# Recommendation tower: zeroing and first fills of R moved to ScalarE, group 1's fills to VectorE, two look-up pairs fewer

### Which function is being tuned?

```python
e = stack([tbl_f[ids[:, f]] for f in range(26)], axis=1)        # (512, 26, 32)
x1 = einsum('bik,bjk,hij->bhk', e,  e, W1) + b1[None, :, None]  # W1 (128, 26, 26)
x2 = einsum('bik,bjk,hij->bhk', x1, e, W2) + b2[None, :, None]  # W2 (128, 128, 26)
z = sum(concatenate([x1, x2], axis=1), axis=-1)                 # (512, 256)
h = concatenate([z, dense_ctx], axis=1)                         # (512, 272)
h = maximum(h @ W_top1 + b_top1, 0)                             # 512 wide
h = maximum(h @ W_top2 + b_top2, 0)                             # 256 wide
y = h @ W_top3                                                  # (512, 1)
```

### Which lines change?

ScalarE zeroes R by a copy of a zero column, at its very start, in place of VectorE's memset ahead of `one_hot`. Its fill of part 0 of group 0 moves ahead of the copy-out of the fifth weight block; parts 1 and 2 stay behind the last. Group 1's R is written by VectorE as in groups 2 and 3. The context weight comes by one DMA of a tiled input instead of eight, and its split is in two halves, on both sides of `mixed_terms(0)`. The pairs (2, 13, 17) and (3, 18, 22) are no longer looked up, so that four fields are gathered instead, and group 1's first look-up stands after block 5 and not 7.

```diff
-OH_AT = ((7, 11, 11), (3, 5, 11), (3, 5, 11, 11))
+OH_AT = ((5, 11, 11), (3, 5), (3, 5, 11))
 OH_PAIRS = ((0, 13, 17), (0, 18, 22),
             (1, 3, 5), (1, 13, 17), (1, 18, 22),
-            (2, 3, 5), (2, 8, 10), (2, 13, 17),
-            (3, 3, 5), (3, 8, 10), (3, 13, 17), (3, 18, 22))
+            (2, 3, 5), (2, 8, 10),
+            (3, 3, 5), (3, 8, 10), (3, 13, 17))
-R_ACT = (0, 1)
+R_ACT = (0,)
...
-            for s in range(SLOTS):
-                sp.dma_start(wt1c_in[s * CTX:(s + 1) * CTX, :], a["W_top1"][2 * P:2 * P + CTX, :]).then_inc(wt1c_loaded, 16)
+            sp.dma_start(wt1c_in[:, :], a["ctx_rows"]).then_inc(wt1c_loaded, 16)
...
+            dve.memset(zero[:, :], 0.0).then_inc(zero_made, 1)
             dve.memset(ctx_x[:, :, :, :], 0.0).then_inc(ctx_split, 1)
...
-                if g == G - 2 and part == 0:
+                if g == len(R_ACT) and part == 0:
                     dve.wait_ge(sample_mask, 2)
...
-            dve.memset(R[:, :, :, :], 0.0).then_inc(zeroed, 1)
             one_hot()
+            split_wt1c_high()
             mixed_terms(0)
-            split_wt1c()
+            split_wt1c_low()
             mixed_terms(1)
...
+            act.wait_ge(zero_made, 1)
+            act.copy(R[:, :, :, :], zero[:, :].unsqueeze(2).unsqueeze(3).to_broadcast([P, NT, 4, NF])).then_inc(zeroed, 1)
...
             for n in range(EARLY, len(pre)):
+                if n == at[("v_in", 0, 4)]:
+                    fill_r(0, 0)
                 take_out(n)
-            for part in range(len(PARTS)):
-                fill_r(0, part)
+            fill_r(0, 1)
+            fill_r(0, 2)
             for n in range(TB):
                 copy_block(0, n)
-            fill_r(1, 0)
             z_copy(0, (1, 0))
```

More of the change, by code:

```diff
@@ L109, in build @@
         sample_of = sb("sample_of", [P, 4])
+        zero = sb("zero", [P, 1])
         idx = sb("idx", [P, G, NF], I32)
@@ L194, in build @@
         w1x_copied = sem("w1x_copied")
+        zero_made = sem("zero_made")
         zeroed = sem("zeroed")
@@ L590, in build_b, with split_wt1c_high @@
                 products(1, across).then_inc(pairs, 1)
[L592 to L596, removed]
+            mid, lo, low = slice(P // 2, 3 * P // 4), slice(3 * P // 4, P), slice(P // 2, P)
+            def split_wt1c_high():
+                dve.wait_ge(wt1c_loaded, 16)
                 dve.tensor_copy(wt1c[:, :], wt1c_in[:, :]).then_inc(wt1c_split, 1)
@@ L599, in split_wt1c, with split_wt1c_low @@
                 dve.tensor_tensor(wt1c_rest[0][low, :], wt1c_in[low, :], wt1c[low, :], ALU.subtract).then_inc(wt1c_split, 1)
+            def split_wt1c_low():
                 dve.wait_ge(wt1c_split, 2)
@@ L987 @@
 _INS = (["dense_ctx", "ids"] + [f"tbl_{f}" for f in range(NF)]
-        + ["W_top1", "b_top1", "W_top2", "b_top2", "W_top3", "L0_rec_W1", "L0_rec_b1", "L0_rec_W2", "L0_rec_b2", "octet_ids", "place_ids"])
+        + ["W_top1", "b_top1", "W_top2", "b_top2", "W_top3", "L0_rec_W1", "L0_rec_b1", "L0_rec_W2", "L0_rec_b2", "octet_ids", "place_ids", "ctx_rows"])
 def kernel(**inputs):
@@ L1001 @@
     inputs["place_ids"] = _np.transpose(picked, (2, 0, 1))
+    inputs["ctx_rows"] = _np.tile(_np.asarray(inputs["W_top1"])[2 * P:2 * P + CTX], (SLOTS, 1))
     nc = _bacc.Bacc("TRN2", target_bir_lowering=False, num_devices=1)
```

### Where does the old version spend its time?

One profiled execution on the slowest core, in us unless ns is written; L12 is line 12 of the kernel. 1 busy time (PEld: TensorE's weight loads), 2 busy tenths in 40 slices (PEclk: granted clock), 3 DMA queues, 4 the chain that ended last, 5 costly groups with the idle time before them and its releaser, 6 DMA issues.

```text
span 153.6 us, 5416 instructions
## 1 busy us (share of the span) xinstructions
PE 141.7 (92%) x2331; PEld 128.6 (84%) x2331; DVE 103.3 (67%) x339; ACT 70.6 (46%) x176; POOL 78.7 (51%) x88
## 2 busy tenths in 40 slices
PE   6999995899984999995899999999999999999994
PEld 6979953677874889995797999998999999899992
DVE  6868999999991069999326999944999994000000
ACT  1129950324396779019335920355660055690042
POOL 3777777877777777777777777773000000000000
PEclk9999999999999999999789999999999999999999
DMA  6986434951110142200001421110212000032000
GB/s 113 380 185 159 129 131 147 250 145 50 17 15 13 17 78 61 49 13 17 9 17 17 84 72 28 15 17 9 46 35 70 0 0 4 4 74 68 4 0 1
DMA packets 8810, 9.76 MB, mean 64 GB/s; under 512 B 2961, under 2 KB 7791, under 8 KB 8481
## 3 DMA queue, kind: packets, MB, share of 16 engines
q1 hardware_dynamic: 5678, 8.07, 17.7%
q0 software_dynamic: 2560, 1.32, 6.5%
q10 hardware_dynamic: 548, 0.04, 0.2%
HBM read 8.37 MB, written 1.04 MB: 61 GB/s over the span
## 4 chain that ended last, share of the span: by engine, by line
PE 66%; DVE 22%; DMA 5%; issue 4%; ACT 1%; SPq 1%; DVEq 0%
PE h2y L755 11%; PE ring L711 8%; PE ring L690 6%; PE h2y L760 6%; PE ring L739 5%; PE h2y L809 5%; DMA w<-in_L_rec_W 5%; DVE l L562 5%; PE ring L719 4%; PE ring L712 4%; PE ring L677 4%; DVE emb L523 2%; PE ring L720 2%; PE ring L635 2%; DVE r L608 2%
## 5 line engine op out<-in xcount | busy, mean ns | idle before, releaser
L358 POOL DMA_INDIRECT emb<-in_tbl,idx x80 | 77.9, 973 | 25.7 <-issue 24.1
L755 PE MATMUL h2y<-t_in,v_in 128*128 128x128 f32 x208 | 24.0, 275 | 0.0
L755 PEld LDWEIGHTS h2y<-t_in,v_in 128*128 128x128 f32 x208 | 23.8, 192 | 0.2
L711 PE MATMUL ring<-r,l 64*64 64x52 f32 x512 | 18.8, 224 | 4.8 <-issue 4.6
L711 PEld LDWEIGHTS ring<-r,l 64*64 64x64 f32 x512 | 17.0, 138 | 7.4 <-issue 6.5
L918 ACT COPY t_in<-ring 128x416 f32<-128x416 f32 x32 | 15.2, 529 | 13.2 <-PE ring L712 11.8
L519 DVE TENSOR_TENSOR ctx_x<-ring,mask 128x512 f32<-128x512 f32 x10 | 6.9, 686 | 18.4 <-PE ring L739 18.2
L712 PE MATMUL ring<-r,l 64*64 64x52 f32 x512 | 19.0, 224 | 0.3 <-issue 0.3
L712 PEld LDWEIGHTS ring<-r,l 64*64 64x64 f32 x512 | 17.0, 138 | 0.0
L562 DVE TENSOR_TENSOR l<-sg_b,l 128x192 f32<-128x192 f32 (+5 forms) x72 | 16.1, 298 | 0.1
L562 DVE TENSOR_TENSOR l<-sg_a,l 128x192 f32<-128x192 f32 (+5 forms) x72 | 15.7, 297 | 0.0
(11 more groups left out here) (142 smaller groups left out, 240.2 us busy)
## 6 DMA issues: line engine op xcount, KB each, us to landing
w2t<-in_L_rec_W SPq DMA_DIRECT2D x1, 1664.0 KB, 7.2
emb<-in_tbl,idx POOLq DMA_INDIRECT x80, 2.5
octet<-in_octet_ids SPq DMA_DIRECT2D x1, 1250.0 KB
wt<-in_W_top SPq DMA_DIRECT2D x2, 512.0 KB, 8.8
small_tbl<-in_tbl SPq DMA_DIRECT2D x8, 125.0 KB
gram_scratch<-t_in SPq DMA_DIRECT2D x4, 169.0 KB
gram<-gram_scratch SPq DMA_DIRECT2D x4, 126.0 KB
w<-in_L_rec_W SPq DMA_DIRECT2D x1, 338.0 KB, 7.9
```

The lines of the kernel that those rows point to most:

```text
L358: pool.indirect_dma_start(out=emb[:, g, f * K:(f + 1) * K], out_offset=None, in_=a[f"tbl_{f}"][:, :], in_offset=bass.IndirectOffsetOnAxis( ...
L711: pe.matmul(banks[h][0:HALF, s], l[r, t, 0:HALF], fields, start=True, stop=True)
L755: last = pe.matmul(z2p, v_in[:, j, :], t_in[:, j, :], start=(start and j == 0), stop=(stop and j == NF - 1))
```

### How fast was the old version?

| | |
|---|---|
| time, median of 3 (lowest to highest) | 156.27 us (155.42 to 156.29) |
| the profiled execution: time, span | 155.39 us, 153.6 us |
| granted TensorE clock, mean | 0.989 |
| TensorE busy | 141.7 us (92%) |
| VectorE busy | 103.3 us (67%) |
| ScalarE busy | 70.6 us (46%) |
| GpSimd busy | 78.7 us (51%), 80 gathers, 1.3 us apart |
| TensorE, first product of groups 0, 1, 2, 3 | 48.33, 73.53, 100.11, 127.18 us |
| VectorE, one fill of R of parts 0, 1, 2 (L554) | 1.88, 1.61, 0.42 us |

### What happened to the run time?

The edit saved 4.5% of the run time.

The changed kernel takes 148.78 us (median of 4, 148.63 to 149.68) against 156.28 us (median of 4, 155.42 to 157.88) of the kernel before: ratio 0.955, 95% interval 0.949 to 0.961. Some executions of a kernel fall in a slower state, over 1.5% above its fastest one, so every ratio here is taken over the other, fast executions alone and can differ from the quotient of the two medians. The profiled executions fell from a span of 153.6 to 146.9 us, 6.7 us less; that of the kernel before was the fastest of its four (155.42 us), so the gain of the medians, 7.5 us, is 0.8 us larger.

A forecast was written before the change was run, and what follows sets the result against it. The prediction took TensorE as the bound (92% busy), losing time in three waits. Its terms, −2.1 −1.9 −0.8 −2.1, summed to −6.9 us, so 149.4 us, range 147.8 to 151.8.

The forecast's parts named there:

- Zeroing on ScalarE: Before the first product with the mixed terms: ScalarE zeroes R instead of VectorE, TensorE's 2.11 us wait goes, −2.1 us.
- the gathers as close: Gathered fields land just before VectorE wants them: 86.1 against 86.8 us in group 2, about 114.5 against 116.7 us last.
- Group 0's fills in the gaps: Before group 0's products: four of ScalarE's twelve fills run in weight-copy gaps, −2.1 us less perhaps 0.2, summed as −1.9.
- Group 1's R on VectorE: Before group 1's products: VectorE writes R instead of ScalarE, start near 68.5 us, another −0.8 us or so.
- Two look-ups fewer: On TensorE: two look-ups fall away at 1.06 us each, −2.1 us; VectorE also loses 3.5 us of picking.
- the steps up to group 1: The terms at the mixed terms, group 0's start and group 1's start: −2.1, −1.9 and −0.8 us.

### Why was the prediction right on the whole, and where not?

Forecast were 149.4 us, in a range of 147.8 to 151.8; measured were 148.78 us. The main cause of the gain is that TensorE, which sets the end, lost most of three waits and two look-ups. The waits ahead of the mixed terms, of group 0 and of group 1 were 2.11, 2.40 and 2.24 us and are 1.06, 0.26 and 0.66 us, and each look-up left out had been 1.06 us of its time. In the profiled executions the first product of the mixed terms came 1.3 us earlier, group 0 gained 1.6 us more, group 1 0.8, group 2 2.2 and group 3 0.8, 6.7 us in all.

Four parts were undone alone in the changed kernel. With R zeroed by VectorE again the kernel took 151.58 us (ratio to the kernel before 0.971 in place of 0.955), with group 1's fills on ScalarE again 151.45 us (0.968), with all twelve pairs 151.64 us (0.969), with group 0's fills behind the last copy again 152.03 us (0.970). These losses add up to 11.6 us against a gain of 7.5, so they are not independent. In the traces with group 1's fills on ScalarE and with group 0's fills last the clock also fell again, and with twelve pairs there was a new wait of 0.7 us. That is not a full account of the excess.

- **Zeroing on ScalarE, forecast −2.1 us: mis-sized, −1.3 us.** The prediction let VectorE go straight on to the mixed terms and said that splitting the context weight in two moves no work. It moves a wait: the early half reads a load of 256 KB that lands 8.4 us after its issue, and VectorE stood 2.49 us for it. With the split put back whole behind the first mixed terms, TensorE had no wait there at all (24.95 us for 26.07). The zeroing took ScalarE 2.96 us, where 3.5 was forecast from 1.04 ns per element of a copy; that copy's row gives 529 ns for 416 elements, which is 1.27 ns. Nothing hung on it, since ScalarE had nothing else to do until 9.4 us.
- **That miss cost nothing in the end.** With the split put back whole the kernel took 148.85 us, ratio 0.953 and not measurably other than 0.955: groups 0 and 1 started 1.2 and 1.3 us earlier, and then VectorE waited 2.60 us for gathered fields of group 2. The prediction named the gathers as close, with landing at 86.1 us and use at 86.8. In the changed kernel they landed at 86.3 us and were used at 86.79 without a wait; with the split whole they were wanted at 85.6 and landed at 88.2.
- **Group 0's fills in the gaps, forecast −1.9 us: right in mechanism, −1.6 us.** The fills behind the last weight copy went from 5.41 to 3.14 us, 2.27 less, where 2.1 was forecast. But the fills ahead of the fifth copy made the chain of weight copies longer: from the first product with the mixed terms to ScalarE's first fill behind the last copy it took 15.49 us before and 16.13 us after. That is 0.64 us, where 0.2 was allowed for; TensorE's visible wait for the late copy was 0.24 us of it. With all fills behind the last copy again, that stretch was 15.49 us, and group 0 started 1.7 us later.
- **Group 1's R on VectorE, forecast −0.8 us: −0.83 us.** VectorE's part came as forecast, counted from group 0's start: R and the products were ready 24.2 us behind it, where 24.1 was forecast. All of it stood 1.2 us later than forecast, since group 0 did. VectorE's first look-up of group 1 came 4.20 us earlier than before and not 5.35. TensorE was ready 1.9 us later than forecast, 1.2 of it again from group 0 and most of the rest from short waits inside group 0's products, which were 0.3 us before and are 0.59 and 0.3 us after. Moving the fills paid because ScalarE's last ones stand behind its ReLUs: with them back on ScalarE group 1 started 1.45 us later.
- **Two look-ups fewer, forecast −2.1 us: right for TensorE's time, and too small for the whole.** With them back the span was 2.6 us longer; 2.1 of it are the look-ups, and a wait of 0.7 us for the larger one-hot on VectorE came with them.
- **Left out altogether: the clock.** Before, behind the 2.24 us wait ahead of group 1, the granted clock fell to 0.62 and 0.52 for some 4 us, where 1.00 is 2.4 GHz and 0.50 the lower level of 1.2 GHz, and the same stretch of products took 4.82 us in place of 3.45. The page before showed it as two slices below full clock, and it was not priced. Eight idle products in that wait, in the kernel before, kept the clock full in the trace and made the kernel faster by 1.0% (ratio 0.984 to 0.995), with group 1 starting when it did. In the changed kernel the stretch from group 1's start to group 2's is 2.15 us shorter: 1.06 us of it is the look-up, and with the clock kept full in the kernel before that stretch alone became 0.98 us shorter, so that the rest is for the most part this.

So it is in part luck that the forecast came out near, because its misses had both signs: the steps up to group 1 gave 3.75 us and not 4.8, and behind it the clock gave about 1 us that the sum did not have.

The Trainium skill, in "TensorE: Matmul & The Clock Gate" (What's actually happening), gives this clock gate two states, 1.2 GHz when the array is idle and 2.4 GHz when it is busy. The values of 0.50 to 0.52 in whole 2 us stretches here agree, and 0.62 or 0.82 are then stretches that hold both.

Open: why the last gather for group 2 took 5.2 us to land in the kernel with the whole split, and 3.3 us otherwise; the stores and loads of group 1's products had moved up beside it. Two parts of the change were not tried apart. One is the single load of the context weight: the eight small loads were issued until 13.4 us and each took 2.8 us or more to land, so the early half of the split would have waited for them too, for how long is not shown. The other is the earlier place of group 1's first look-up: VectorE picks its rows 6.04 us behind group 0's start before and 4.76 us behind it after. VectorE set group 1's start, so from these numbers I estimate that with the old place group 1 would start up to 1.3 us later, which is more than the 0.83 us gained in this step.

### What carries over to other kernels?

Price a wait of the bounding engine by more than its length: look in the clock row just behind it, since the work that follows may run at half speed. When an engine is freed of work, follow it to its next wait before the gain is booked, and check what each moved-up step reads and when that lands. And when a gain at the start does not reach the end, look for a stream that runs at its own pace, here the gathers at 1.25 us each, and see how much of a lead over it is left.

### What did the runs show of the hardware that had not been expected?

- The granted clock fell to about half for some 4 us behind a TensorE wait of only 2.24 us, but not behind each such wait. In the profiled execution of the kernel before, the wait of 2.40 us ahead of group 0 had no fall behind it (1.00 from 48 to 54 us), while one of 2.39 us at the same place, in the changed kernel with group 0's fills all behind the last weight copy, had one (0.82, then 0.75, over 4 us each). The mean clock of whole executions comes at 1.00, 0.989 and 0.978. It does not order their times strictly: with idle products in the wait ahead of group 1, six executions at 1.00 took 154.38 to 155.08 us, three at 0.989 took 154.58, 155.45 and 156.90 us, and one at 0.978 took 157.36 us. The length of the wait by itself does not say whether the clock will fall.
- One load of 256 KB in place of eight of 32 KB shortened the issue from 4.70 to 1.45 us, and landed 8.4 us after it, where the eight small ones landed 2.8 to 5.9 us after theirs (median 3.2). Both were behind the same loads in their queue.
- A copy of one zero column over 128x3328 numbers took ScalarE 2.96 us, 0.89 ns for each, and a memset of the same size took VectorE 2.83 us and 0.64 us of idle time ahead of it.
